# A routed mixture of experts: row buffers freed after transposing, three accumulators instead of two

### What does this kernel compute?

```python
combine = (jax.nn.one_hot(tki, E, dtype=tkw.dtype) * tkw[..., None]).sum(1)
g = jax.nn.silu(jnp.einsum('th,eih->tei', h, w_gate))
u = jnp.einsum('th,eih->tei', h, w_up)
routed = jnp.einsum('tei,ehi->th', g * u * combine[:, :, None], w_down)
sg = jax.nn.silu(h @ sh_gate.T)
shared = sg * (h @ sh_up.T) @ sh_down.T
return (routed + shared).reshape(B, S, Hd)
```

### What was edited?

A third accumulator is allotted, cleared, added to in turn and summed at the end. VectorE copies the row numbers of each tile to a small ring of its own, from which the add reads them, and a row buffer is loaded again once its transposes and its weight are done. The add of tile i-8 must have landed before the copy for tile i. `RING`, `YRING` and the places where TensorE reads the expert number stay.

```diff
-RING, YRING, NACC = 8, 4, 2
+RING, YRING, IRING, NACC = 8, 4, 8, 3
@@ sparse_experts
+        ids = u.sb("me_ids", [P, IRING, 1], I32)
@@ sync
                     if i >= RING:
-                        k = i - RING
-                        sp.wait_ge(added[k % NACC], 16 * (k // NACC + 1))
+                        sp.wait_ge(xT_psum, i - RING + 1)
+                        sp.wait_ge(w_ready, i - RING + 1)
@@ vector, weight(i)
                     dve.wait_ge(picked, i + 1)
+                    if i >= IRING:
+                        k = i - IRING
+                        dve.wait_ge(added[k % NACC], 16 * (k // NACC + 1))
+                    dve.tensor_copy(ids[:, i % IRING], x[:, i % RING, D + ME:D + ME + 1].bitcast(I32))
                     dve.tensor_reduce(wsel[:, i % 3], pick[:, i % 2], AX_X, ALU.add).then_inc(w_ready, 1)
@@ gpsimd
-                    at = bass.IndirectOffsetOnAxis(x[:, i % RING, D + ME:D + ME + 1].bitcast(I32), axis=0)
+                    at = bass.IndirectOffsetOnAxis(ids[:, i % IRING], axis=0)
@@
                 for k in range(NACC):
-                    pool.wait_ge(added[k], 16 * (MT // NACC))
+                    pool.wait_ge(added[k], 16 * ((MT - 1 - k) // NACC + 1))
```

### What does the profiler show before the change?

How to read it: one execution, slowest core, us unless ns; L and a number is a source line. 1 busy time by engine, 2 the same in 40 slices (tenths; PEclk the granted TensorE clock), 3 DMA queues, 4 the chain that set the end, 5 groups by cost and what they waited for, 6 DMA issues and landing times. The chain is left out here.

```text
span 4186.1 us, 45675 instructions
## 1 busy us (share of the span) xinstructions
PE 2655.5 (63%) x13636; PEld 2026.4 (48%) x13636; DVE 1939.6 (46%) x4885; ACT 956.3 (23%) x2074; POOL 964.8 (23%) x824
## 2 busy tenths in 40 slices
PE   0368888874499964499991333307886265587784
PEld 0346666762255543388881222206675243455552
DVE  8366666658566634001112777722222542344443
ACT  0112222213156620122220111102221010233331
POOL 0011111110000022300004000031112477566663
PEclk9975555557699975799996666658998577899997
DMA  6010000002534201445444000065544634576776
GB/s 237 8 33 0 0 0 0 0 11 53 79 52 59 36 7 58 157 160 192 164 164 146 8 8 0 8 224 187 189 167 176 246 130 149 111 119 113 114 120 152
DMA packets 248253, 401.69 MB, mean 96 GB/s; under 512 B 73388, under 2 KB 197240, under 8 KB 234280
## 3 DMA queue, kind: packets, MB, share of 16 engines
q1 hardware_dynamic: 195880, 310.33, 24.1%
q0 software_dynamic: 52224, 89.56, 10.3%
HBM read 256.54 MB, written 142.96 MB: 95 GB/s over the span
## 5 line engine op out<-in xcount | busy, mean ns | idle before, releaser
L1886 POOL DMA_INDIRECT scr_acc<-me_y,me_x x224 | 348.9, 1558 | 217.6 <-DMA scr_acc<-me_y,me_x 138.4
L1792 PE MATMUL banks<-me_w_all,me_xT 128*128 x896 | 252.7, 405 | 76.5 <-ACT me_xT L1825 57.1
L1053 DVE TENSOR_REDUCE ah_max<-banks 128x1 f32<-128x640 f32 (+4 forms) x224 | 208.1, 954 | 118.2 <-PE banks L942 117.8
L2169 PE MATMUL banks<-eg_xT,eg_w 128*128 128x256 f32 x1024 | 233.5, 387 | 6.8 <-DVE eg_xT L2202 3.5
L2181 PE MATMUL banks<-eg_w,eg_hT 128*128 128x256 f32 x1024 | 225.6, 379 | 0.0
L1034 ACT ACTIVATE ah_probs<-banks 128x512 f32<-128x512 f32 x336 | 191.5, 596 | 130.5 <-PE banks L973 79.8
L2043 POOL DMA_INDIRECT l_tc_y<-scr_y_slots,l_pos x96 | 93.2, 971 | 545.3 <-PEq L2032 516.7
L1792 PEld LDWEIGHTS banks<-me_w_all,me_xT 128*128 128x128 f32 x896 | 153.1, 190 | 134.7 <-issue 121.2
L2169 PEld LDWEIGHTS banks<-eg_xT,eg_w 128*128 128x128 f32 x1024 | 198.7, 195 | 37.0 <-issue 9.1
L1860 DVE SCALAR_TENSOR_TENSOR me_hid<-banks,me_w,me_silu 128x128 f32<-128x128 f32 x224 | 78.6, 351 | 295.6 <-ACT me_silu L1835 295.6
L1646 POOL DMA_INDIRECT scr_rows<-me_rows,rg_pos x192 | 184.8, 963 | 106.9 <-issue 61.8
(11 more groups left out here) (527 smaller groups left out, 5596.3 us busy)
## 6 DMA issues: line engine op xcount, KB each, us to landing
ec_w<-in_m_w SPq DMA_DIRECT2D x36, 1282.0 KB, 6.2
eg_w<-in_m_w SPq DMA_DIRECT2D x36, 1028.0 KB, 5.0
eg_w<-in_m_w SPq DMA_DIRECT2D x36, 1024.0 KB, 7.0
me_x<-scr_rows SPq DMA_DIRECT2D x224, 146.0 KB, 2.4
scr_slots<-ssm_zeros SPq DMA_DIRECT2D x5, 4096.0 KB
ec_x<-scr_slots SPq DMA_DIRECT2D x40, 512.0 KB, 6.6
me_w_all<-in_m_w SPq DMA_DIRECT2D x4, 3072.0 KB, 23.9
eg_x<-scr_slots SPq DMA_DIRECT2D x40, 256.0 KB, 6.9
```

The costliest lines, as they stand in the source:

```text
L1053: dve.tensor_reduce(mx[:, G % 2, qc, heads[0]:heads[0] + k], src, AX_X, ALU.max).then_inc(pair_free[n % 2], 1)
L1792: mm = pe.matmul(ps[:, 2 + i % 2, 0:2 * P], xT[:, i % 3, d], w, start=(d == 0), stop=(d == DC - 1))
L1886: pool.indirect_dma_start(g.scr_acc[i % NACC], at, y[:, i % YRING], None, compute_op=ALU.add).then_inc(added[i % NACC], 16)
L2169: mm = pe.matmul(ps[:, k % 4, 0:TS], wA[:, i % AHEAD, d * F + f * P:d * F + (f + 1) * P], xT[:, i % 2, d, :], start=(d == 0), stop=(d == D ...
```

### How fast was the old version?

| what | before |
|---|---|
| time, median | 4190.34 us |
| profiled execution: time, span | 4188.09 us, 4186.1 us |
| TensorE / VectorE / GpSimd busy, whole span | 2655.5 / 1939.6 / 964.8 us |
| L1886, indirect add on GpSimd, 224 times | 348.9 us busy, 217.6 idle before, 138.4 of that until an earlier add landed |
| L1792, gate and up products | 252.7 us busy, 76.5 idle before |
| L1780, transposes of the rows | 92.3 us busy, 85.7 idle before, 83.3 of that until a tile's load landed |
| load of a tile, issue to landing | 2.4 us |

### What did the forecast say?

The prediction took the adds to pace the tile loop, with DMA and TensorE's gaps holding the changed kernel at 2.1 us a tile: 4190 - 76 + 16 = 4130 us, range 4092 to 4172 us.

### Did it help?

The kernel now needs 2.5% less time.

| | before | after |
|---|---|---|
| time, median | 4190.54 us (4 runs) | 4083.7 us (4081.27 to 4088.55, 4 runs) |
| ratio of the runs | | 0.9746, 95% interval 0.973 to 0.9763 |
| span of the profiled execution | 4186.1 us | 4081.6 us |
| start of the first indirect add | 3595.9 us | 3599.4 us |
| first to last add start, 223 steps | 543.8 us, 2.439 us each | 424.9 us, 1.905 us each |

The kernel is 2.5% faster. The three stretches add up to the difference of the spans: 3.5 - 118.9 + 10.9 = -104.5 us. All of the gain lies in the loop over the tiles, and a tenth of it is given back behind the loop.

A forecast was written before the change was run, and what follows sets the result against it.

The forecast's parts named there:

- Adds come in pairs and an accumulator is free after 5.24 us: Tile loop before: two adds 1.86 us apart, then a 1.83 us wait; accumulator free 5.24 us after an add starts.
- TensorE isn't the limit: Tile loop: TensorE busy 75 of 100 us; two gate-up groups follow in 1.76 us where no load is late.
- Both waits go: Tile loop: three accumulators allow an add every 1.75 us; row loads run up to eight tiles ahead, off TensorE's path.
- What stops the pace short of 1.86 us is DMA, with adds landing later and TensorE's gaps staying, hence 2.1 us: Tile loop: DMA share 0.67 would be about 0.88 at 1.86 us; 2.1 us a tile gains 76 us.
- 14 us behind the loop for summing a third accumulator and 2 us ahead of it for clearing: Outside the loop: final sums read 3.1 MB more at 230 GB/s, 14 us; clearing overlaps with routing, 2 us.
- The way to a slower kernel, three adds in flight each landing after 7.9 us: Adds share queue and DMA engines: 7.9 instead of 5.24 us, pace stays 2.44 us, total 4206 us; chance of slower 0.11.

### Why was the prediction right in its direction and wrong in its size?

**The main cause.** Two closed loops with nearly the same pace held the kernel before at 2.44 us a tile, and with both opened it runs at 1.905 us, close to the 1.56 + 0.30 us that GpSimd takes for one add and the gap behind it. One loop is that of the accumulators: a new add to an accumulator can't start until the last has landed, about 5 us after its start, which over two of them gives 2.5 us. The other is that of the row buffers: load, compute, add, landing, and only then the next load into the same buffer, 18 to 19 us over eight buffers, which gives 2.3 us. With the third accumulator alone the kernel took 4171.75 us (0.9961 of before), with the early freeing alone 4211.27 us (1.0053), with both 4083.7 us (0.9746). The first alone is stopped at 2.30 us by the row buffers, the second alone at 2.52 us by the accumulators. The 2.52 us are 0.08 us more than before, where both loops were closed; why stays open. That GpSimd's add is what is left shows with adds of only 32 rows, which take it 1.31 instead of 1.56 us: the pace fell to 1.645 us. That the row buffers are a matter of depth and not of how they are freed is shown by the run with three accumulators, twelve row buffers and the old freeing: 4087.26 us.

**Adds come in pairs and an accumulator is free after 5.24 us: right in kind, the size taken from one pair.** The 5.24 us over two accumulators would allow an add every 2.62 us, slower than the 2.44 us that the same prediction read. In the kernel before, the 108 adds that waited for their accumulator started a median 4.68 us after the last add to it. With two accumulators and rows always at hand the pace was 2.52 us, 5.04 us for two adds. With three accumulators either size allows less than 1.86 us, so this cost the forecast nothing. The Trainium skill, page "Perfetto Trace Analysis", section "DMA Instruction — SWDGE (GPSIMD)", says that the profiled end of such an instruction is the end of descriptor generation, not of the transfer. The traces agree: an add is shown as 1.56 us long, and it landed a median 4.2 us after it was issued in the run with the early freeing alone.

**TensorE isn't the limit: right.** The prediction took 1.76 us for its pace; with adds of 32 rows the whole loop ran at 1.645 us, so TensorE needs less than that reading. Its busy share of 95% in the changed kernel looks like a limit and isn't one.

**Both waits go (GpSimd's for its accumulator, TensorE's for row loads that hang on an add): right**, and it was the sum of two that mattered. The prediction didn't ask what each was worth alone, so it couldn't say that one without the other gives next to nothing. A later sum, ahead of the run with the third accumulator alone, put the row buffers' lap at 15.5 us, by which that change would have brought nearly all of the gain; the lap was 18.4 us and the gain 17 us.

**What stops the pace short of 1.86 us is DMA, with adds landing later and TensorE's gaps staying, hence 2.1 us: this is the step that failed.** The DMA share did rise to 0.88 as forecast, but the adds landed no later for it. The copy of a result into its buffer waits until the add four tiles back has landed, and where it waited it started a median 4.14 us after that add's start (184 copies), against 4.25 us (202 copies) in the run with the early freeing alone, at a share of 0.64. The next add to the same accumulator starts 5.6 us on, three adds later, so GpSimd waited for one only 7 times, 2.1 us in all. With four accumulators the share was 0.93 to 0.96 and those copies did start later, a median 5.05 us after the add (172 copies), but four accumulators leave 7.4 us for it, and the pace fell to 1.866 us. TensorE's gaps didn't stay either. The idle time before the weight loads of the gate-up products went from 134.7 to 46.5 us, with the register reads where they were, so most of it wasn't a cost of the reads; that it came from a pipeline that ran dry again and again fits, and no run parts the two. The pace was 1.905 us, 0.045 above the bare 1.86 of GpSimd and not 0.24. Over 224 tiles the error is 224 x 0.195 = 44 us, which is nearly all of the 46 us between 4130 and 4083.7 us, and it is why the time lies 8 us below the 4092 us that the range began with.

**14 us behind the loop for summing a third accumulator and 2 us ahead of it for clearing: nearly right.** From the last add start to the end it was 10.9 us more. The first add started 3.5 us later, but clearing isn't the cause that this suggests: with four accumulators it started at 3595.4 us, 0.5 us earlier than with two, and with two accumulators and the early freeing at 3600.6 us. These starts scatter by some 5 us whatever is cleared.

**The way to a slower kernel, three adds in flight each landing after 7.9 us: refuted** by the same unbroken row of adds. Its sum was off too: 7.9 us over three accumulators is 2.63 us a tile, which is slower than the 2.44 us that it was said to keep.

### What carries over to other kernels?

Where two engines or queues each wait for the same event (here the landed add), write down the lap of each ring and divide by its depth; the pace is the largest of these and of the busiest engine's own time. If two of these paces lie close together, as 2.5 and 2.3 us did here, removing one wait shows next to nothing, and a trial of one half alone would have thrown away a change that is worth 2.5% with the other. Compute the new pace from the largest term that stays (1.86 us here) and don't simply add idle time read in a starved pipeline: here most of it went with the starvation. Before a mechanism is built for freeing buffers early, try a deeper ring; the Trainium skill, page "Perfetto Trace Analysis", section "Optimization Strategy", reads a gap that repeats on the engine that should be saturated as a possible shortage of buffers, and here four more row buffers did the same as the early freeing.

### What did the runs show of the hardware that was not expected?

- An indirect add of 32 rows holds GpSimd for 1.31 us, one of 128 rows for 1.56 us: 96 rows are worth only 0.25 us, so fewer and fuller adds should pay.
- Of TensorE's two clock levels (1.2 and 2.4 GHz) the lower came after an idle time of 2.4 us in the run with the third accumulator alone: granted clock 0.66 on average over the 5 us from 3860 us on, back at 1.00 from 3865 us, when it worked without such a gap.
- The DMA engines kept up at a busy share of 0.93 to 0.96 in the loop of the run with four accumulators, with no loss in the pace of adds, though the adds that result copies waited for landed some 0.9 us later than with three.
